# First attention of a gated four-layer block: sums of squared queries on four column blocks of the array, copied and turned

## The chip, the cores and the metric

The kernel runs on one core of a Trainium2 chip. The metric is the device time of one execution in microseconds; the time before is the median of three runs. The five engines of the core (TensorE, VectorE, ScalarE, GpSimd, SyncE) each run their own list of instructions in order and wait for each other by semaphores.

## What is computed

Four layers, each a cross attention and a feed-forward, on x of 8 x 128 rows with 256 features. Each sublayer adds tanh(gate) times its output to x. Only the first attention is touched:

```python
def _L0_xattn_ref(hidden_states, encoder_hidden_states, Wq, Wk, Wv, Wo, gq, gk):
    q = (hidden_states @ Wq).reshape(B, Sq, H, D)
    k = (encoder_hidden_states @ Wk).reshape(B, Skv, H, D)
    v = (encoder_hidden_states @ Wv).reshape(B, Skv, H, D)
    q = rmsnorm(q, gq)
    k = rmsnorm(k, gk)
    ...
```

It has 16 heads of 128. The part that matters is rmsnorm of q: each query of each head is divided by sqrt(mean of its 128 squares + 1e-5). The kernel doesn't divide the queries. It applies the inverse root as a scale inside the exponential of the softmax, and for the maximum that the exponential subtracts.

## The kernel before, in words

The 1024 rows are worked in two chunks of 512 (four batches of 128). Stage n = 2s + c is sublayer s of chunk c, so the first attention is `wide(0)` and `wide(1)`, with s = 0. Each engine has its own `wide`, written out by hand as a loop over steps i, in which several heads are in flight: step i projects the queries of head i, has the scores and sums of squares of head i-1, turns the weights of head i-3, and has the values of head i-4.

TensorE in step i, in this order: the query projection of head i (L519, four passes), the transposes of its keys (L535), the sums of squares of head h = i-1 (L549), its scores (L560), the transposes of the normalised weights of head i-3 (L575), the values of head i-4 (L586). A float32 matmul is two instructions in the profile, a transpose one. After the last head, steps 17 to 19 have the output products (L504), the first of which wait for the last head's sums to be read (L566).

The sums of squares are there on the partitions of the queries. For each of the four batches, the squared queries (features by queries) are the weights and a 128x128 tile of ones is the moving tensor, so all 128 columns of the result hold the same sum:

```python
mm = nc.tensor.matmul(bank[6][:, b * P:(b + 1) * P],
                      q2_ring[h % 2][:, b * P:(b + 1) * P], ones[:, :],
                      start=True, stop=True)
```

ScalarE in step i: copies the queries out of the bank (L1054), squares them (L1058; the next step of TensorE waits for it), copies the turned keys (L1060) and the turned weights (L1067), then takes the four exponentials of head i-1 (L1075), which wait for the negated maximum `nb`.

VectorE in step i, h = i-1: reads one column of each of the four sums and makes `q_var` (L1510, called at L1694); the reciprocal of the softmax sums of head i-2 (L1699); the row maximum of the scores (L1710); waits for `q_root` from GpSimd and makes the negated, scaled maximum (L1514, called at L1714); then, for 24 of the 32 heads (all of chunk 0, heads 0 to 7 of chunk 1), unpacks half a piece of the feed-forward's 4-bit weights (`unpack`, four operations on 128x512); then copies the values of head i-4 out of their bank (L1725). After step 4 come the layer norm statistics of the next stage, after step 8 its normalisation, after step 12 of chunk 0 the angles for a later layer, after step 2 of chunk 1 its rotations.

GpSimd for each head: the scaling of a key four heads ahead (L1323, while there is one), the inverse root of `q_var` (L1338), the normalisation of the weights of the head before (L1353).

Of the kernel before, what the change touches and what calls it, by code (L numbers as in the profile page):

```python
# [31 lines left out]
ALU = mybir.AluOpType  # L32
# [3 lines left out]
P = 128  # L36
B = 8
CB = 4
# [5 lines left out]
HEADS = 16  # L44
# [89 lines left out]
def build(nc, dram, out):  # L134
    with ExitStack() as ctx:
# [5 lines left out]
        def sem(name):  # L141
            sems[name] = ctx.enter_context(nc.semaphore(name))
            return sems[name]

        bank = [ctx.enter_context(nc.psum_tensor(f"bank{i}", [P, 512], F32)) for i in range(8)]
# [3 lines left out]
        ident = consts[:, 0:128]  # L149
# [70 lines left out]
        L2_wvT = split(Bw[:, 5120:6144], "p (h n) -> p h n", h=8)  # L220
        L2_wo = split(Bw[:, 6144:10240], "p (h n) -> p h n", h=HEADS)
        mask_bias = R[:, 0:1024]

        h_ring = ring(S, 1024, 3)
        act_ring = ring(S, 0, 2)
# [96 lines left out]
            sem("p_norm"), sem("pt_mm"), sem("pt_cp"), sem("ot_mm"), sem("ot_cp"))  # L322

        centring, wq_mm, wq_cp = sem("centring"), sem("wq_mm"), sem("wq_cp")
        mask_set, gqk_set, ss_read, q_root = sem("mask_set"), sem("gqk_set"), sem("ss_read"), sem("q_root")

        g_mm, u_mm, g_act, h_done, d_mm = sem("g_mm"), sem("u_mm"), sem("g_act"), sem("h_done"), sem("d_mm")

# [110 lines left out]
        def _(pe):  # L439
# [39 lines left out]
            def wide(n):  # L479
# [30 lines left out]
                for i in range(HEADS + 4):  # L510
# [28 lines left out]
                    if 0 <= h < HEADS:  # L539
                        qT = q_ring[h % 2]  # L540
                        if s == 0:
                            pe.wait_ge(q_sq, base + h + 1)
                            if h == 0:
                                if n:
                                    pe.wait_ge(resid_done, 2 * n - 1)
                            else:
                                pe.wait_ge(ss_read, base + h)
                            for b in range(CB):
                                mm = nc.tensor.matmul(bank[6][:, b * P:(b + 1) * P],  # L549
                                                      q2_ring[h % 2][:, b * P:(b + 1) * P], ones[:, :],  # L550
                                                      start=True, stop=True)
                            mm.then_inc(ss_mm, 1)
                            pe.wait_ge(kT_cp, base + h + 1)
                        else:
                            pe.wait_ge(q_cp, base + h + 1)
                        if h >= 2:
                            pe.wait_ge(ex, base + h - 1)
                        for b in range(CB):
                            keys = heads[:, h, b * P:(b + 1) * P] if s == 0 else ctxT[:, CB * c + b, :]
                            mm = nc.tensor.matmul(bank[2 + h % 2][:, b * P:(b + 1) * P], qT[:, b * P:(b + 1) * P],  # L560
                                                  keys, start=True, stop=True)
                        mm.then_inc(s_mm, 1)
# [7 lines left out]
                    if 0 <= h < HEADS:  # L570
                        pe.wait_ge(p_norm, base + h + 1)
                        if h:
                            pe.wait_ge(pt_cp, base + h)
                        for b in range(CB):
                            mm = nc.tensor.transpose(bank[4][:, b * P:(b + 1) * P],  # L575
                                                     p_ring[h % 4][:, b * P:(b + 1) * P], ident)
                        mm.then_inc(pt_mm, 1)
                    h = i - 4
                    if 0 <= h < HEADS:
                        pe.wait_ge(pt_cp, base + h + 1)  # L580
# [910 lines left out]
        def _(dve):  # L1491
# [17 lines left out]
            def ts(o, a, s1, s2, op0, op1=ALU.bypass):  # L1509
                return nc.vector.tensor_scalar(o, a, s1, s2, op0, op1) if s2 is not None else \  # L1510
                    nc.vector.tensor_scalar(o, a, s1, None, op0)  # L1511
# [162 lines left out]
            def wide(n):  # L1674
# [13 lines left out]
                for i in range(HEADS + 4):  # L1688
                    h = i - 1
                    if 0 <= h < HEADS:  # L1690
                        if s == 0:
                            dve.wait_ge(ss_mm, base + h + 1)
                            ss = bank[6][:, :].rearrange("p (b k) -> p b k", b=CB)[:, :, 0]
                            ts(q_var[:, h % 2, :], ss, 1.0 / P, 1e-5, ALU.mult, ALU.add).then_inc(ss_read, 1)  # L1694
                    h = i - 2
                    if 0 <= h < HEADS:
                        dve.wait_ge(ex, base + h + 1)
                        if s == 0:
                            nc.vector.reciprocal(row_sum[:, h, :], row_sum[:, h, :]).then_inc(rs, 1)  # L1699
                        else:  # L1700
                            link(nc.vector.reciprocal(row_sum[:, h, :], row_sum[:, h, :]))
                            tt(row_sum[:, h, :], row_sum[:, h, :], any_valid[:, CB * c:CB * c + CB], ALU.mult)\
                                .then_inc(rs, 1)
                    h = i - 1
                    if 0 <= h < HEADS:
                        dve.wait_ge(s_mm, base + h + 1)
                        sc = bank[2 + h % 2][:, :]
                        if s != 0:
                            link(tt(sc, sc, mask_bias[:, CT * c:CT * (c + 1)], ALU.add))
                        link(nc.vector.tensor_reduce(neg_max[:, h, :], sc.rearrange("p (b k) -> p b k", b=CB), AX,  # L1710
                                                     ALU.max))
                        if s == 0:
                            dve.wait_ge(q_root, base + h + 1)
                            stt(neg_max[:, h, :], neg_max[:, h, :], -1.0, q_rstd[:, h, :], ALU.mult, ALU.mult)\  # L1714
                                .then_inc(nb, 1)
                        else:
                            ts(neg_max[:, h, :], neg_max[:, h, :], -float(P) ** -0.5, None, ALU.mult)\
                                .then_inc(nb, 1)
                    h = i - 1
                    if s == 0 and 0 <= h < HEADS and HEADS * c + h < 24:  # L1720
                        unpack((HEADS * c + h) // 2, h % 2)
                    h = i - 4
                    if 0 <= h < HEADS:
                        dve.wait_ge(ot_mm, base + h + 1)
                        nc.vector.tensor_copy(heads[:, h, :], bank[5 + 2 * (h % 2)][:, :]).then_inc(ot_cp, 1)  # L1725
                    if i == 4:
                        if n == 0:
                            dve.wait_ge(ld["x1"], 16)
                        moments(n + 1)
                    if i == 8:  # L1730
                        normalise(n + 1)
                    if n == 0 and i == 12:
                        angles()
                    if n == 1 and i == 2:
                        rotations()
                    if n == 9 and i == 10:
                        cast_ff2()
# [569 lines left out]
```

## Time and profile before

| what | us |
|---|---|
| median of 3 runs | 1193.73 (1193.5 to 1198.17) |
| the profiled execution | 1198.73 |
| its span, first to last instruction | 1196.9 |
| TensorE busy | 1055.1 |
| VectorE busy | 751.5 |
| ScalarE busy | 600.5 |
| GpSimd busy | 388.4 |
| mean granted TensorE clock | 0.956 of full speed |

Busy time is the union of an engine's instructions; a busy TensorE is not one at its peak. Times in the rows are in microseconds from the start of the span. A row of the timeline is a run of like instructions: start, duration, engine, line, operation, output<-input, shapes, count, and in brackets how long the engine was idle before it and who ended that. Matmul rows have the used part of the array (rows*columns).

### The profile page before, as it was taken

To read this page: it belongs to the slowest core of one execution; us is meant where nothing else is said; L and a number is where in the kernel's file an instruction comes from. 1 tells how busy PE (TensorE), PEld (TensorE's weight loads), DVE (VectorE), ACT (ScalarE), POOL (GpSimd) and SP (SyncE) were. 2 spreads that over 40 slices of the span, in tenths; PEclk is the share of its full clock that TensorE was granted. 3 is DMA by queue.
4 is the path that set the end of the run, shared out by engine and by line. 5 is a ranking of instruction groups with operands and counts; after the bars stand their busy time and mean duration, and the time that the engine had idled before them with its cause. 6 is when DMAs were issued, how large, how long until landed. Compare 5 with 4: busy or idle time off the path is not lost. (4 is left out here: it accounts for less than half of the span.)

```text
span 1196.9 us, 17925 instructions
## 1 busy us (share of the span) xinstructions
PE 1055.1 (88%) x5996; PEld 797.8 (67%) x5996; DVE 751.5 (63%) x1739; ACT 600.5 (50%) x1982; POOL 388.4 (32%) x429
## 2 busy tenths in 40 slices
PE   6989998899899999477888998997788888799998
PEld 2667865778788887254577987895554555567775
DVE  4588627853267657567766725736775777766645
ACT  5656546574222111476655614631347888654442
POOL 0354303552321001365523301214028777750000
PEclk9999999999999999698989999998987999899899
DMA  8111100010100000300050000002000000000000
GB/s 304 46 37 48 42 0 19 1 29 1 44 1 1 1 1 17 160 1 1 2 201 16 1 1 1 2 1 102 1 1 1 2 2 1 1 1 1 18 1 18
DMA packets 14009, 33.72 MB, mean 28 GB/s; under 512 B 4064, under 2 KB 7776, under 8 KB 12896
## 3 DMA queue, kind: packets, MB, share of 16 engines
q1 hardware_dynamic: 13920, 32.59, 7.8%
q8 instruction: 50, 0.82, 0.3%
q14 instruction: 39, 0.32, 0.1%
HBM read 31.53 MB, written 1.05 MB: 27 GB/s over the span
## 5 line engine op out<-in xcount | busy, mean ns | idle before, releaser
L1249 ACT ACTIVATE S<-bank,n_max 128x128 f32<-128x128 f32 (+1 forms) x384 | 134.2, 400 | 28.1 <-DVE n_max L2069 28.0
L1446 POOL TENSOR_TENSOR S<-S,n_sum 128x512 f32<-128x512 f32 (+2 forms) x104 | 103.3, 1013 | 93.4 <-DVE n_sum L2079 93.2
L504 PE MATMUL bank<-A,H 128*128 128x256 f32 x512 | 114.1, 380 | 1.1 <-DVE q_var L1510 1.1
L1353 POOL TENSOR_TENSOR S<-S,row_sum 128x512 f32<-128x512 f32 x64 | 66.7, 1042 | 138.2 <-DVE row_sum L1507 132.7
L504 PEld LDWEIGHTS bank<-A,H 128*128 128x128 f32 x512 | 96.0, 190 | 15.4 <-issue 1.4
L1249 ACT ACTIVATION_READ_ACCUMULATOR S<-bank,n_max 128x1 f32 x384 | 93.3, 245 | 0.0
L2069 DVE TENSOR_REDUCE n_max<-bank 128x4 f32<-128x512 f32 (+1 forms) x96 | 61.5, 642 | 44.4 <-PE bank L898 43.5
L911 PEld LDWEIGHTS bank<-consts,S 128*128 128x128 f32 (+1 forms) x400 | 45.7, 146 | 63.1 <-POOL S L1446 51.9
L1075 ACT ACTIVATE S<-bank,neg_max,q_rstd 128x128 f32<-128x128 f32 x128 | 57.0, 456 | 55.6 <-DVE neg_max L1514 55.6
L911 PE MATMUL bank<-consts,S 128*128 128x128 f32 (+1 forms) x400 | 64.1, 297 | 21.5 <-POOL S L1446 15.7
L1382 POOL TENSOR_TENSOR H<-A,consts 128x448 f32<-128x448 f32 (+1 forms) x32 | 32.3, 1012 | 143.9 <-DVE w L1909 96.3
L519 PE MATMUL bank<-xT,A 128*128 128x512 f32 x128 | 63.4, 618 | 10.5 <-ACT S L1058 7.9
L1075 ACT ACTIVATE S<-bank,neg_max 128x128 f32<-128x128 f32 x128 | 45.3, 366 | 46.1 <-DVE neg_max L1511 46.1
L586 PE MATMUL bank<-S,ctx_tok 128*128 128x128 f32 x512 | 67.6, 275 | 0.0
L1725 DVE COPY H<-bank 128x512 f32<-128x512 f32 x64 | 44.0, 687 | 36.2 <-PE bank L586 35.6
L1338 POOL TENSOR_TENSOR q_rstd<-q_var,minus_half 128x4 f32<-128x4 f32 x32 | 32.3, 1008 | 94.7 <-DVE q_var L1510 94.7
L586 PEld LDWEIGHTS bank<-S,ctx_tok 128*128 128x128 f32 x512 | 62.6, 192 | 0.2
L1323 POOL TENSOR_TENSOR H<-H,k_ss 128x512 f32<-128x512 f32 x28 | 35.6, 1273 | 82.0 <-DVE k_ss L1514 82.0
L898 PE MATMUL bank<-H,X 32*128 32x512 f32 (+1 forms) x192 | 57.2, 670 | 4.4 <-ACT X L1221 3.9
L709 PE MATMUL bank<-Bw,S 128*128 128x256 f32 x256 | 60.3, 379 | 0.0
L1507 DVE TENSOR_TENSOR S<-bank,H 128x512 f32<-128x512 f32 (+1 forms) x48 | 33.1, 690 | 38.8 <-PE bank L753 37.8
L1054 ACT ACTIVATE S<-bank 128x512 f32<-128x512 f32 x64 | 38.7, 604 | 34.0 <-PE bank L524 26.0
(286 smaller groups left out, 2727.1 us busy)
## 6 DMA issues: line engine op xcount, KB each, us to landing
Bw<-in_L_wo SPq DMA_DIRECT2D x2, 2048.0 KB, 11.9
Bw<-in_moe_w SPq DMA_DIRECT2D x1, 3072.0 KB, 13.8
A<-in_moe_w SPq DMA_DIRECT2D x1, 2992.0 KB, 9.8
A<-in_L_wq SPq DMA_DIRECT2D x1, 2048.0 KB, 12.8
Bw<-in_L_wqT SPq DMA_DIRECT2D x1, 2048.0 KB, 7.6
x_sb<-in_x SPq DMA_DIRECT2D x2, 512.0 KB, 8.9
A<-in_L_wk SPq DMA_DIRECT2D x1, 1024.0 KB, 8.4
Bw<-in_L_wvT SPq DMA_DIRECT2D x1, 1024.0 KB, 5.7
```

Source lines behind the costliest of these rows:

```text
L504: mm = nc.tensor.matmul(bank[6 + b // 2][:, (b % 2) * D:(b % 2 + 1) * D], heads[:, h, b * P:(b + 1) * P], out_w[s][:, h, :], start=(h == 0 ...
L519: mm = nc.tensor.matmul(bank[0][:, :], L0_wq[:, f, i * P:(i + 1) * P], xT[:, c, f, :], start=(f == 0), stop=(f == 1))
L586: mm = nc.tensor.matmul(bank[5 + 2 * (h % 2)][:, b * P:(b + 1) * P], ctx_tok[:, CB * c + b, :], pt_ring[h % 2][:, b * P:(b + 1) * P], star ...
L709: mm = nc.tensor.matmul(bank[6 + b // 2][:, (b % 2) * D:(b % 2 + 1) * D], h_ring[m % 3][0:w, b * P:(b + 1) * P], ff0_down[0:w, m, :], star ...
L898: mm = nc.tensor.matmul(dst[:, 0:w], nqT[bt % 2][rows, f * P:(f + 1) * P], kbd[f][t % 2][rows, 0:w], start=True, stop=True)
L911: mm = nc.tensor.transpose(bank[6 + gi % 2][0:w, u * P:(u + 1) * P], np_ring[gi % 6][:, u * w:(u + 1) * w], ident)
L1075: e = nc.scalar.activation(p_ring[h % 4][:, cols], bank[2 + h % 2][:, cols], ACT.Exp, bias=neg_max[:, h, b:b + 1], scale=q_rstd[:, h, b:b ...
L1249: e = nc.scalar.activation(np_ring[gi % 6][:, cols], bank[2 + gi % 4][:, cols], ACT.Exp, bias=n_max[:, slot, 4 * j + u:4 * j + u + 1], acc ...
L1353: nc.gpsimd.tensor_tensor(v, v, broadcast(row_sum[:, h, :], [P, CB, P]), ALU.mult)\
L1446: nc.gpsimd.tensor_tensor(p, p, broadcast(total, [P, m, w]), ALU.mult).then_inc(n_pn, 1)
L1725: nc.vector.tensor_copy(heads[:, h, :], bank[5 + 2 * (h % 2)][:, :]).then_inc(ot_cp, 1)
L2069: nc.vector.tensor_reduce(top, sc, AX, ALU.max, negate=True).then_inc(n_nb, 1)
```

## The change

The squared queries become the moving tensor and 32 columns of the ones the weights. Each of the four batches writes another block of 32 partitions of bank 6, so the sums stand in rows: partition 32b + r, column t holds the sum of query t of batch b, for each r of 0 to 31. VectorE copies this 128x128 block to `ss_rows` in SBUF. TensorE turns it with one transpose into the next 128 columns of the bank, behind the weights' transposes of its step. VectorE then reads columns 0, 32, 64 and 96 of the turned block and makes `q_var`, now after the row maximum. From head 3 on, VectorE's copy of the values of head h-3 stands between `q_var` and the negated maximum; before, it stood behind the unpack. The last three heads' values are still copied at the old place. The number of sums per head and everything else stay the same.

```diff
--- before.py
+++ after.py
@@ -220,6 +220,7 @@
         L2_wvT = split(Bw[:, 5120:6144], "p (h n) -> p h n", h=8)
         L2_wo = split(Bw[:, 6144:10240], "p (h n) -> p h n", h=HEADS)
         mask_bias = R[:, 0:1024]
+        ss_rows = R[:, 4096:4224]
 
         h_ring = ring(S, 1024, 3)
         act_ring = ring(S, 0, 2)
@@ -322,7 +323,8 @@
             sem("p_norm"), sem("pt_mm"), sem("pt_cp"), sem("ot_mm"), sem("ot_cp"))
 
         centring, wq_mm, wq_cp = sem("centring"), sem("wq_mm"), sem("wq_cp")
-        mask_set, gqk_set, ss_read, q_root = sem("mask_set"), sem("gqk_set"), sem("ss_read"), sem("q_root")
+        mask_set, gqk_set, ss_read, q_root, ss_cp, ss_turn = (
+            sem("mask_set"), sem("gqk_set"), sem("ss_read"), sem("q_root"), sem("ss_cp"), sem("ss_turn"))
 
         g_mm, u_mm, g_act, h_done, d_mm = sem("g_mm"), sem("u_mm"), sem("g_act"), sem("h_done"), sem("d_mm")
 
@@ -546,8 +548,8 @@
                             else:
                                 pe.wait_ge(ss_read, base + h)
                             for b in range(CB):
-                                mm = nc.tensor.matmul(bank[6][:, b * P:(b + 1) * P],
-                                                      q2_ring[h % 2][:, b * P:(b + 1) * P], ones[:, :],
+                                mm = nc.tensor.matmul(bank[6][32 * b:32 * (b + 1), 0:P], ones[:, 0:32],
+                                                      q2_ring[h % 2][:, b * P:(b + 1) * P],
                                                       start=True, stop=True)
                             mm.then_inc(ss_mm, 1)
                             pe.wait_ge(kT_cp, base + h + 1)
@@ -575,6 +577,10 @@
                             mm = nc.tensor.transpose(bank[4][:, b * P:(b + 1) * P],
                                                      p_ring[h % 4][:, b * P:(b + 1) * P], ident)
                         mm.then_inc(pt_mm, 1)
+                    h = i - 1
+                    if s == 0 and 0 <= h < HEADS:
+                        pe.wait_ge(ss_cp, base + h + 1)
+                        nc.tensor.transpose(bank[6][:, P:2 * P], ss_rows, ident).then_inc(ss_turn, 1)
                     h = i - 4
                     if 0 <= h < HEADS:
                         pe.wait_ge(pt_cp, base + h + 1)
@@ -1690,8 +1696,7 @@
                     if 0 <= h < HEADS:
                         if s == 0:
                             dve.wait_ge(ss_mm, base + h + 1)
-                            ss = bank[6][:, :].rearrange("p (b k) -> p b k", b=CB)[:, :, 0]
-                            ts(q_var[:, h % 2, :], ss, 1.0 / P, 1e-5, ALU.mult, ALU.add).then_inc(ss_read, 1)
+                            nc.vector.tensor_copy(ss_rows, bank[6][:, 0:P]).then_inc(ss_cp, 1)
                     h = i - 2
                     if 0 <= h < HEADS:
                         dve.wait_ge(ex, base + h + 1)
@@ -1710,6 +1715,13 @@
                         link(nc.vector.tensor_reduce(neg_max[:, h, :], sc.rearrange("p (b k) -> p b k", b=CB), AX,
                                                      ALU.max))
                         if s == 0:
+                            dve.wait_ge(ss_turn, base + h + 1)
+                            ss = bank[6][:, P:2 * P].rearrange("p (b r) -> p b r", b=CB)[:, :, 0]
+                            ts(q_var[:, h % 2, :], ss, 1.0 / P, 1e-5, ALU.mult, ALU.add).then_inc(ss_read, 1)
+                            if h >= 3:
+                                dve.wait_ge(ot_mm, base + h - 2)
+                                nc.vector.tensor_copy(heads[:, h - 3, :], bank[5 + 2 * ((h - 3) % 2)][:, :])\
+                                    .then_inc(ot_cp, 1)
                             dve.wait_ge(q_root, base + h + 1)
                             stt(neg_max[:, h, :], neg_max[:, h, :], -1.0, q_rstd[:, h, :], ALU.mult, ALU.mult)\
                                 .then_inc(nb, 1)
@@ -1720,7 +1732,7 @@
                     if s == 0 and 0 <= h < HEADS and HEADS * c + h < 24:
                         unpack((HEADS * c + h) // 2, h % 2)
                     h = i - 4
-                    if 0 <= h < HEADS:
+                    if 0 <= h < HEADS and (s != 0 or h >= HEADS - 3):
                         dve.wait_ge(ot_mm, base + h + 1)
                         nc.vector.tensor_copy(heads[:, h, :], bank[5 + 2 * (h % 2)][:, :]).then_inc(ot_cp, 1)
                     if i == 4:
```

## Rows read from the trace of the kernel before

**Rows 1.** The page's first section: busy time, share of the span, instructions
```profile
PE 1055.1 (88%) x5996; PEld 797.8 (67%) x5996; DVE 751.5 (63%) x1739; ACT 600.5 (50%) x1982; POOL 388.4 (32%) x429
```

**Rows 2.** Timeline of VectorE, one step of chunk 0: start, duration, engine, line
```profile
81.96 0.15 DVE L1510 TENSOR_SCALAR q_var<-bank 128x4 f32<-128x4 f32 x1
...
82.11 0.66 DVE L1710 TENSOR_REDUCE neg_max<-bank 128x4 f32<-128x512 f32 x1
83.31 0.92 DVE L1514 SCALAR_TENSOR_TENSOR neg_max<-neg_max,q_rstd 128x4 f32<-128x4 f32 x1 [0.53 <-POOL q_rstd L1338]
84.15 0.41 DVE L1510 TENSOR_SCALAR R<-R 128x512 int32<-128x512 int32 x1
...
86.97 0.69 DVE L1725 COPY H<-bank 128x512 f32<-128x512 f32 x1
87.58 0.15 DVE L1510 TENSOR_SCALAR q_var<-bank 128x4 f32<-128x4 f32 x1
```

**Rows 3.** Timeline of GpSimd in the same step
```profile
82.19 1.01 POOL L1338 TENSOR_TENSOR q_rstd<-q_var,minus_half 128x4 f32<-128x4 f32 x1 [2.34 <-DVE q_var L1510]
83.17 1.04 POOL L1353 TENSOR_TENSOR S<-S,row_sum 128x512 f32<-128x512 f32 x1
```

**Rows 4.** Timeline of VectorE, two successive variances near the end of chunk 0
```profile
129.42 0.15 DVE L1510 TENSOR_SCALAR q_var<-bank 128x4 f32<-128x4 f32 x1
...
134.31 0.15 DVE L1510 TENSOR_SCALAR q_var<-bank 128x4 f32<-128x4 f32 x1
```

**Rows 5.** Timeline of TensorE, the last steps of chunk 1
```profile
248.97 1.98 PE L519 MATMUL bank<-xT,A 128*128 128x512 f32 x4 [1.35 <-ACT S L1058]
...
254.34 1.88 PE L519 MATMUL bank<-xT,A 128*128 128x512 f32 x4
...
256.50 1.06 PE L549 MATMUL bank<-ones,S 128*128 128x128 f32 x8
257.39 1.06 PE L560 MATMUL bank<-H,S 128*128 128x128 f32 x8
...
259.62 1.88 PE L519 MATMUL bank<-xT,A 128*128 128x512 f32 x4
...
275.44 1.06 PE L549 MATMUL bank<-ones,S 128*128 128x128 f32 x8
...
278.55 3.62 PE L504 MATMUL bank<-A,H 128*128 128x256 f32 x16
```

**Rows 6.** Timeline of TensorE in a later attention, around matmuls on column blocks
```profile
1007.19 1.09 PE L911 MATMUL bank<-consts,S 128*128 128x128 f32 x8
1008.21 0.64 PE L934 MATMUL bank<-H 128*32 128x128 f32 x16
1008.79 0.70 PE L898 MATMUL bank<-H,X 32*128 32x512 f32 x2
```

**Rows 7.** Groups of VectorE by line and shape: busy us, mean ns | idle
```profile
L1507 DVE TENSOR_TENSOR H<-bank,sinx 128x128 f32<-128x128 f32 x16 | 4.7, 292 | 0.5
```

**Rows 8.** Timeline of VectorE and GpSimd, the same moment in chunk 1
```profile
254.55 0.69 DVE L1725 COPY H<-bank 128x512 f32<-128x512 f32 x1
...
254.54 1.04 POOL L1323 TENSOR_TENSOR H<-H,k_ss 128x512 f32<-128x512 f32 x1
```

**Rows 9.** Timeline of VectorE in chunk 1, heads 8 and 14
```profile
245.12 0.92 DVE L1514 SCALAR_TENSOR_TENSOR neg_max<-neg_max,q_rstd 128x4 f32<-128x4 f32 x1 [0.53 <-POOL q_rstd L1338]
...
277.63 0.18 DVE L1699 RECIPROCAL row_sum<-row_sum 128x4 f32<-128x4 f32 x1 [0.94 <-ACT S L1075]
```

**Rows 10.** Timeline of ScalarE, from a head's first exponential to the next query copy
```profile
254.63 0.46 ACT L1075 ACTIVATE S<-bank,neg_max,q_rstd 128x128 f32<-128x128 f32 x1 [0.39 <-DVE neg_max L1514]
...
256.39 0.60 ACT L1054 ACTIVATE S<-bank 128x512 f32<-128x512 f32 x1
```

**Rows 11.** Windows: length, busy (x instructions) PE PEld DVE ACT POOL, clock, DMA, GB/s
```profile
220.60:224.00 3.40, 3.40 (x18) 3.40 (x17) 2.80 (x5) 1.91 (x9) 2.69 (x3) 0.50 0.00 0
219.78:225.40 5.62, 5.31 (x29) 5.13 (x30) 4.95 (x9) 3.31 (x12) 3.27 (x3) 0.70 0.00 0
```

## The prediction

> **What bounds the kernel now.** The page's first section comes first: TensorE is busy for 88% of the span, VectorE for 63% [rows 1]. These are averages; the change lies in the 32 head steps of the first attention (two chunks of 16 heads), so I read the timeline there, engine by engine.
>
> VectorE first. In one step with an unpack [rows 2] the variance (q_var, L1510) starts at 81.96, the row maximum (L1710) at 82.11, the negated maximum (L1514) at 83.31, the four unpack operations run from 84.15, the head copy (L1725) starts at 86.97 and the next q_var at 87.58. The step is 5.62 us, and VectorE has one hole in it: 0.53 us before L1514, waiting for GpSimd. GpSimd's rows say why [rows 3]: the root (L1338) starts 0.23 after q_var and takes 1.01. GpSimd's next operation (L1353) starts at 83.17 and ends at 84.21; L1514, on four columns, takes 0.92 and ends at 84.23, with it. So the ring q_var, root, L1514, unpack, copy is what repeats: 1.35 + 0.84 + 2.82 + 0.61. The first three heads of a chunk have no head copy: the same ring without 0.61, 5.01. Steps without a key scaling on GpSimd have a shorter unpack, 4.89 from 129.42 to 134.31 [rows 4].
>
> The unpack ends with 24 heads, so heads 8 to 15 of chunk 1 have none. There TensorE runs without a hole: 5.28 us a step from 254.34 to 259.62 [rows 5]. So 24 heads are set by VectorE and GpSimd, five steps by TensorE (q projections at 248.97 to the last sums of squares at 275.44).
>
> **The change, part by part.**
>
> *TensorE, sums of squares (L549).* Before, eight passes of 0.11: 0.89 from 256.50 to 257.39 [rows 5]. After, the four heads' blocks have 32-column weights and different column blocks. The later attentions run such matmuls (L934, 128*32) [rows 6]: sixteen start at 1008.21 and the next form at 1008.79, 0.58 for four rounds of four, so about 0.11 a round; two rounds then take 0.36 up to the next form. Entering costs too: eight 128-column passes started at 1007.19, which at 0.11 each and 0.05 for the first would end at 1008.12, and L934 starts 0.09 later. So 0.45 replaces 0.89.
>
> The Trainium skill's page "TensorEngine Tiling (Array Packing)", section "Tiling Modes", lets independent column tiles run in parallel and says that a change of mode drains the engine; its "Theoretical Speedup" table gives up to 4x. By 4x alone the part would take 0.22 instead of 0.45, and the total below would be about 1.1 us lower (five TensorE-bound steps); the rows, with their two gaps of 0.09, decide for 0.45.
>
> *TensorE, the added transpose.* One pass, 0.11. It waits for VectorE's new copy, and the value matmuls (L586) and the next q projection are queued behind it. Net in a step set by TensorE: -0.44 + 0.11 = -0.33, so 4.95 instead of 5.28.
>
> *VectorE, the new copy of 128x128 out of the bank.* No row has it. From below 0.15 (q_var, four columns of a bank) [rows 2], from above 0.69 (128x512) [rows 2]; nearest is a 128x128 operation out of a bank, 0.29 [rows 7]. I take 0.29, of which 0.08 overlaps the next instruction, as in rows 2 (0.69 lasting, 0.61 to the next start): 0.21.
>
> *VectorE, the order.* Before, reciprocal and maximum lay behind q_var, in the shadow of the root. Now they lie ahead of it: copy 0.21, reciprocal 0.08, maximum 0.66, its own semaphore 0.04, together 0.99, then q_var. What the root's shadow now covers is the head copy, moved from behind the unpack. From q_var to L1514 it stays 1.35, as the root sets it. New step: 0.99 + 1.35 + 0.84 + 2.82 = 6.00 against 5.62, +0.38. Said as a ledger: +0.21 copy, +0.78 no longer hidden, -0.61 now hidden. For heads 0 to 2 of each chunk there is no head copy to hide: 6.00 against 5.01, +0.99. A copy beside a running GpSimd operation takes 0.69 as elsewhere [rows 8], so I charge nothing for that.
>
> *The cover.* From the start of the new copy, q_var is ready at 0.99. The transpose is ready at 0.29 + 0.08 + 0.28 + 0.04, about 0.7 (0.28: eight passes at 0.11 last 1.06; 0.08 and 0.04 are estimates of the two hand-overs from the starts in rows 2, 3 and 5), so hidden by 0.3. The value matmuls end near 1.6, the head copy then ends near 2.25, and L1514 is due at 2.34: hidden by 0.1, and a further 0.8 late would be taken up by L1353, with whose end L1514 ends anyway. TensorE reaches its transpose about 0.9 before the copy is there (its own step is 4.95 in 6.00), in steps of 5.27 without key scaling about 0.25. If that cover goes, each 0.1 late costs 0.1 on up to 24 steps.
>
> *Sum, chunk 0.* Heads 0 to 2: 3 x 0.99 = 2.97. Heads 3 to 14: 12 x 0.38 = 4.56. Tail: the output matmuls wait for head 15's q_var (L566), now 0.99 later in its step, and stand behind the transpose and head 12's values: +1.2. Together 8.7.
>
> *Sum, chunk 1.* Heads 0 to 2: 2.97; heads 3 to 7: 5 x 0.38 = 1.90; 4.9 so far. Change to TensorE's pace: before, TensorE was a step ahead and the q projection at 248.97 came 3.85 after L1514 at 245.12 [rows 9], 5.2 after q_var. Now TensorE has to do transpose, values (1.4 after the copy's start) and a whole step of 4.95: 6.35, so +1.15. Five steps at -0.33: -1.65. Tail: q_var of head 15 now stands behind the reciprocal of head 14, which waits for ScalarE (0.94 before, at 277.63, where nothing hung on it) [rows 9]; from L1514 of head 14 that is 0.9, then 1.8 of exponentials (254.63 to 256.39) [rows 10], then 0.8 for reciprocal and maximum, while TensorE's own work for the step takes 3.1 (275.44 to 278.55) [rows 5]: an estimate of +1.5. Together 4.9 + 1.15 - 1.65 + 1.5 = 5.9.
>
> Total +14.6. After each chunk the tail is TensorE without a hole (L504 from 278.55), so nothing gives it back. The profiled execution took 1198.73, span 1196.9 and 1.8 around it; it becomes 1213.3. Its time is 5.0 above the median shown, 1193.73; with the same 14.6 the median becomes **1208.3 us**.
>
> **Rivals.**
>
> *The tiles run one after another.* Then the change doesn't do what it says: 0.89 + 0.18 + 0.11 for 0.89, a TensorE step of 5.57. Five steps lose 0.3 instead of winning 0.33 (+3.1), the hand-over and the four steps without key scaling lose 0.3 each (+1.5): 1213. Against it: sixteen L934 in 0.58, where sixteen passes at 0.11 would take 1.8 [rows 6].
>
> *The hand-over is late.* TensorE waits for the copy with values and q projection behind it, VectorE waits for those values ahead of the negated maximum. If L1514 comes 0.5 later on the 26 steps with both: +13, 1221. For it: two waits in a ring that had none. Against: 0.1 and the further 0.8 that L1353 takes up.
>
> *TensorE sets every step (faster).* If VectorE's longer step were hidden behind TensorE, each head would gain 0.33: 32 x 0.33 = 10.6, 1183. It decides if VectorE's step is under 4.95; it is for the eight heads without unpack. Against: VectorE has no hole in rows 2 but the one for GpSimd, and TensorE waits in the same steps.
>
> *The clock falls.* In the window 220.6 to 224.0 the granted clock was 0.50, that is 1.2 GHz, after TensorE had waited for the long layer norm stretch on VectorE [rows 11]. The changed kernel waits there longer, and also at the normalise and angle steps. Four such stretches of 3.4 us that halve work on the path: 4 x 1.7 = +6.8, 1215. Against: the step around it, 219.78 to 225.40, is still 5.62 at a mean clock of 0.70, as VectorE set it [rows 11]. The Trainium skill ("TensorE: Matmul & The Clock Gate", "Why this matters for your kernels") advises against idle gaps between bursts of matmuls; it speaks for this rival, the second row of that group shows a fall without a price.
>
> *Part is given back.* A transfer or a weight preparation later in the kernel isn't delayed and takes 9 or more of the 14.6: 1197 to 1200. Nothing in the tails points to it.
>
> **How the numbers follow.** Forecast 0.72, tiles one after another 0.05, late hand-over 0.07, clock 0.05, TensorE sets every step 0.06, given back 0.05. Half a per cent, about what a measurement of this kernel can tell from no change, is 6.0 us: under 1187.8 faster, over 1199.7 slower. So faster 0.06, same 0.05, slower 0.89. Bounds of the new copy: 0.14 less or 0.40 more on 24 steps, 1205 to 1218. With the estimates of the two tails (together 3.9, perhaps half of it) the low end is 1203; the high end 1218 holds serial tiles and clock too.
>
> **What would show it.** Right: VectorE steps of 6.0 (5.3 without key scaling), still with a wait of about 0.6 before L1514; the new copy near 0.29; the four sums of squares in about 0.25; TensorE waiting before the turn for the copy; TensorE-bound steps near 4.95. Wrong: VectorE waiting for the transpose or for values in most steps (late hand-over), eight spaced passes (serial tiles), steps of 5.6 or less with unpack, or TensorE without a hole in chunk 0.

## The result and the profile after

The changed kernel took 1219.14 us (median of four runs, 1213.95 to 1219.79) against 1195.95 for the kernel before in four runs (1193.5 to 1198.47). The ratio is 1.0172, with an interval of 1.0141 to 1.0204. On the 1193.73 that the forecast started from, this is 1214.3 us. So it is slower, as forecast, by some 20 us rather than 14.6. The profiled execution took 1219.49.

The page's first section, to be read against [rows 1]:

```profile
span 1217.6 us, 18011 instructions
...
PE 1054.3 (87%) x6020; PEld 779.3 (64%) x6028; DVE 764.7 (63%) x1771; ACT 600.4 (49%) x1982; POOL 386.4 (32%) x429
```

The span grew by 20.7 while TensorE's busy time stayed, so what TensorE got is waiting. VectorE has 13.2 more: 9.3 of that is the 32 new copies, which average 291 ns in the groups by line.

The timeline of VectorE shows one step of chunk 0 with an unpack, as [rows 2] do (line numbers are those of the changed kernel, L1520 is the negated maximum):

```profile
89.01 0.99 DVE L1520 SCALAR_TENSOR_TENSOR neg_max<-neg_max,q_rstd 128x4 f32<-128x4 f32 x1
...
92.74 0.29 DVE L1699 COPY R<-bank 128x128 f32<-128x128 f32 x1
92.95 0.17 DVE L1704 RECIPROCAL row_sum<-row_sum 128x4 f32<-128x4 f32 x1
93.03 0.66 DVE L1715 TENSOR_REDUCE neg_max<-bank 128x4 f32<-128x512 f32 x1
93.73 0.16 DVE L1516 TENSOR_SCALAR q_var<-bank 128x4 f32<-128x4 f32 x1
94.36 0.69 DVE L1723 COPY H<-bank 128x512 f32<-128x512 f32 x1 [0.47 <-PE bank L592]
95.01 0.99 DVE L1520 SCALAR_TENSOR_TENSOR neg_max<-neg_max,q_rstd 128x4 f32<-128x4 f32 x1
```

And GpSimd in that step, as [rows 3]:

```profile
93.97 1.01 POOL L1344 TENSOR_TENSOR q_rstd<-q_var,minus_half 128x4 f32<-128x4 f32 x1 [2.73 <-DVE q_var L1516]
94.94 1.04 POOL L1359 TENSOR_TENSOR S<-S,row_sum 128x512 f32<-128x512 f32 x1
```

The forecast's ring is the chain of operations that closes on itself from head to head: variance, root, negated maximum, unpack. What stands in the shadow of the root runs while VectorE would wait for GpSimd anyway. From negated maximum to negated maximum it is 6.00; the step before was 5.62. The copy starts at 92.74, `q_var` 0.99 later, L1520 1.28 after that. The head copy waits 0.47 for the values, but this lies inside the time that GpSimd needs for the root, and L1520 still ends with GpSimd's L1359 (96.00 and 95.98).

The timeline of TensorE: five turns (the new transposes) in chunk 0, then a whole step late in chunk 1 and the first output products, as [rows 5]:

```profile
52.40 0.33 PE L583 MATMUL bank<-consts,R 128*128 128x128 f32 x1 [1.70 <-DVE R L1699]
...
74.82 0.48 PE L583 MATMUL bank<-consts,R 128*128 128x128 f32 x1 [4.97 <-DVE R L1699]
...
93.09 0.33 PE L583 MATMUL bank<-consts,R 128*128 128x128 f32 x1 [0.73 <-DVE R L1699]
...
100.61 0.33 PE L583 MATMUL bank<-consts,R 128*128 128x128 f32 x1 [2.26 <-DVE R L1699]
...
127.73 0.33 PE L583 MATMUL bank<-consts,R 128*128 128x128 f32 x1 [3.20 <-DVE R L1699]
...
128.80 3.58 PE L521 MATMUL bank<-xT,A 128*128 128x512 f32 x4
...
283.92 1.88 PE L521 MATMUL bank<-xT,A 128*128 128x512 f32 x4
285.64 0.60 PE L537 MATMUL bank<-consts,H 128*128 128x128 f32 x4
286.17 0.43 PE L551 MATMUL bank<-S,ones 128*32 128x128 f32 x8
286.53 1.16 PE L562 MATMUL bank<-H,S 128*128 128x128 f32 x8
287.52 0.60 PE L577 MATMUL bank<-consts,S 128*128 128x128 f32 x4
287.96 0.27 PE L583 MATMUL bank<-consts,R 128*128 128x128 f32 x1
288.07 1.06 PE L592 MATMUL bank<-S,ctx_tok 128*128 128x128 f32 x8
288.96 1.88 PE L521 MATMUL bank<-xT,A 128*128 128x512 f32 x4
...
298.71 3.72 PE L506 MATMUL bank<-A,H 128*128 128x256 f32 x16 [1.25 <-DVE q_var L1516]
```

The step that TensorE sets is 5.04 (283.92 to 288.96) instead of 5.28. In chunk 0 TensorE waits ahead of most turns: 0.73 in a plain step (one with an unpack and a head copy and nothing more), 4.97, 2.26 and 3.20 where VectorE also has the layer norm's statistics, its normalisation and the angles to do. It doesn't wait in head 0, nor in the heads that come just behind a fall of the clock (2, 5, 9, 13 and 14). The q projection at 128.80 then takes 3.58 instead of 1.88. The window shows its clock (columns as in [rows 11], granted clock third from the end):

```profile
128.80:132.20 3.40, 3.40 (x6) 1.23 (x5) 3.07 (x6) 1.52 (x7) 1.83 (x2) 0.50 0.03 13
...
45.00:300.00 255.00, 215.71 (x1315) 149.48 (x1314) 173.08 (x383) 142.45 (x409) 93.79 (x89) 0.95 0.08 23
```

The granted clock is 0.50, that is 1.2 GHz, in seven stretches of 3.4 us inside the attention (from 53.7, 74.2, 101.5, 128.8, 145.9, 234.6 and 261.9); before there were two, one of them between the chunks. The mean over the attention is 0.95; in the kernel before it was 0.99, in this window:

```profile
45.00:280.00 235.00, 216.81 (x1284) 166.88 (x1283) 160.84 (x351) 143.41 (x414) 95.15 (x89) 0.99 0.08 25
```

Whole times of single executions differ by several us for the same kernel. So from here on I compare the **attention**: from the start of its first sums of squares to the start of chunk 1's first output products. Before it was 233.1 (45.45 to 278.55), after 253.2 (45.48 to 298.71): +20.1, of the span's 20.7. By chunks, from the first sums to the first output products of each, it is +11.6 and +8.5, where 8.7 and 5.9 were forecast.

### The profile page after: what moved, and what is told of

Read it like the earlier page. It is cut to its first block and busy times, and to the rows that moved or that the text cites. A ratio compares the mean times of both kernels' runs of the same rounds, so it can differ in the third digit from the quotient of the medians.

```text
span 1217.6 us, 18011 instructions
## 1 busy us (share of the span) xinstructions
PE 1054.3 (87%) x6020; PEld 779.3 (64%) x6028; DVE 764.7 (63%) x1771; ACT 600.4 (49%) x1982; POOL 386.4 (32%) x429
## 5 line engine op out<-in xcount | busy, mean ns | idle before, releaser
L1255 ACT ACTIVATE S<-bank,n_max 128x128 f32<-128x128 f32 (+1 forms) x384 | 134.0, 401 | 28.9 <-DVE n_max L2081 28.8
L1359 POOL TENSOR_TENSOR S<-S,row_sum 128x512 f32<-128x512 f32 x64 | 66.5, 1040 | 136.8 <-DVE row_sum L1513 132.3
L521 PE MATMUL bank<-xT,A 128*128 128x512 f32 x128 | 67.4, 653 | 3.2 <-ACT S L1064 1.3
L1124 ACT ACTIVATE S<-bank 128x512 f32<-128x512 f32 x32 | 19.1, 597 | 73.7 <-PE bank L681 73.7
L1060 ACT ACTIVATE S<-bank 128x512 f32<-128x512 f32 x64 | 38.6, 604 | 32.9 <-PE bank L526 26.0
```

Of the source, the lines that this page charges most:

```text
L521: mm = nc.tensor.matmul(bank[0][:, :], L0_wq[:, f, i * P:(i + 1) * P], xT[:, c, f, :], start=(f == 0), stop=(f == 1))
L1255: e = nc.scalar.activation(np_ring[gi % 6][:, cols], bank[2 + gi % 4][:, cols], ACT.Exp, bias=n_max[:, slot, 4 * j + u:4 * j + u + 1], acc ...
L1359: nc.gpsimd.tensor_tensor(v, v, broadcast(row_sum[:, h, :], [P, CB, P]), ALU.mult)\
```

## Experiments

Where a time is given without a ratio, it is that of one execution.

**The sums on column blocks alone.** The turn, the copy and the new order are left out, so the variances are read from the wrong places of the bank; the instructions are otherwise those of the kernel before.

```diff
-mm = nc.tensor.matmul(bank[6][:, b * P:(b + 1) * P],
-                      q2_ring[h % 2][:, b * P:(b + 1) * P], ones[:, :],
+mm = nc.tensor.matmul(bank[6][32 * b:32 * (b + 1), 0:P], ones[:, 0:32],
+                      q2_ring[h % 2][:, b * P:(b + 1) * P],
                       start=True, stop=True)
...
-ss = bank[6][:, :].rearrange("p (b k) -> p b k", b=CB)[:, :, 0]
+ss = bank[6][:, 0:P].rearrange("p (b r) -> p b r", b=CB)[:, :, 0]
```

> The kernel before with the 32-column weights on four column blocks, and nothing else: no copy, no transpose, the old order on VectorE. It leaves out the turning of the sums, so the variances are read from the wrong places. Theory (VectorE and GpSimd set the 24 heads with an unpack): their steps stay at 5.6 us (4.9 without key scaling); only the five steps set by TensorE get shorter, from 5.28 to about 4.93; the span falls by about 2 us, from 1196.9 to about 1195. Rival (TensorE sets every step): all 32 steps shorter by 0.35, the span by 11 us.

Timeline of VectorE, two successive variances in chunk 0, then of TensorE, one step late in chunk 1:

```profile
80.30 0.15 DVE L1510 TENSOR_SCALAR q_var<-bank 128x4 f32<-128x4 f32 x1
...
85.92 0.15 DVE L1510 TENSOR_SCALAR q_var<-bank 128x4 f32<-128x4 f32 x1
```

```profile
256.80 1.88 PE L519 MATMUL bank<-xT,A 128*128 128x512 f32 x4
...
259.05 0.43 PE L549 MATMUL bank<-S,ones 128*32 128x128 f32 x8
259.40 1.16 PE L560 MATMUL bank<-H,S 128*128 128x128 f32 x8
260.40 0.60 PE L575 MATMUL bank<-consts,S 128*128 128x128 f32 x4
...
261.73 1.88 PE L519 MATMUL bank<-xT,A 128*128 128x512 f32 x4
```

The attention was 230.0 (-3.1), the time 1196.23. Steps with an unpack stayed at 5.62 (80.30 to 85.92); steps set by TensorE fell to 4.93. A shorter TensorE is worth something only in the few steps that TensorE sets, so the idea that it sets every step falls. The size is also seen here: a step saves 0.34, not the 0.44 of the forecast. The sums themselves take 0.35 to the next start, but the scores behind them take 1.00 to the next start where they took 0.89 to 0.90.

**The copy alone.** The new copy is added ahead of `q_var`; nothing reads it, and all else is as before.

```diff
 dve.wait_ge(ss_mm, base + h + 1)
+nc.vector.tensor_copy(ss_rows, bank[6][:, 0:P])
 ss = bank[6][:, :].rearrange("p (b k) -> p b k", b=CB)[:, :, 0]
```

> The kernel before with one more VectorE copy of 128x128 out of bank 6 ahead of the variance of each head, read by nobody. Theory (VectorE and GpSimd set the 24 heads): each of their steps is longer by 0.21, from 5.61 to 5.82 and from 4.89 to 5.10; the span longer by about 5 us. Rival (the copy as such costs nothing, the loss comes from TensorE waiting for it and for the clock): steps unchanged, span within 1 us of before.

Timeline of VectorE in chunk 0:

```profile
85.00 0.92 DVE L1515 SCALAR_TENSOR_TENSOR neg_max<-neg_max,q_rstd 128x4 f32<-128x4 f32 x1 [0.53 <-POOL q_rstd L1339]
...
89.28 0.28 DVE L1694 COPY R<-bank 128x128 f32<-128x128 f32 x1
...
90.81 0.92 DVE L1515 SCALAR_TENSOR_TENSOR neg_max<-neg_max,q_rstd 128x4 f32<-128x4 f32 x1 [0.53 <-POOL q_rstd L1339]
```

The step is 5.81 (before 5.62) and the wait for the root is still 0.53. The copy's 0.2 goes into the step one to one, as anything does that stands in this ring outside the root's shadow. Attention 238.0, +4.9; time 1205.53.

**The order alone.** Sums as before, no copy and no turn, but `q_var` behind the row maximum and the head copy behind `q_var`.

```diff
-    dve.wait_ge(ss_mm, base + h + 1)
-    ss = bank[6][:, :].rearrange("p (b k) -> p b k", b=CB)[:, :, 0]
-    ts(q_var[:, h % 2, :], ss, ...).then_inc(ss_read, 1)
...
     link(nc.vector.tensor_reduce(neg_max[:, h, :], ...))
     if s == 0:
+        dve.wait_ge(ss_mm, base + h + 1)
+        ss = bank[6][:, :].rearrange("p (b k) -> p b k", b=CB)[:, :, 0]
+        ts(q_var[:, h % 2, :], ss, ...).then_inc(ss_read, 1)
+        if h >= 3:
+            dve.wait_ge(ot_mm, base + h - 2)
+            nc.vector.tensor_copy(heads[:, h - 3, :], bank[5 + 2 * ((h - 3) % 2)][:, :])\
+                .then_inc(ot_cp, 1)
         dve.wait_ge(q_root, base + h + 1)
...
-    if 0 <= h < HEADS:
+    if 0 <= h < HEADS and (s != 0 or h >= HEADS - 3):
```

> The kernel before with VectorE's new order alone: reciprocal and maximum ahead of the variance, the head copy behind it, with sums of squares, banks and TensorE's order as before. Theory (the ring of VectorE and GpSimd): 0.78 leaves the shadow of the root and 0.61 goes into it, so steps with a head copy go from 5.61 to about 5.78, the first three heads of a chunk from 5.0 to about 5.8; the span longer by about 8 us. Rival (the order costs nothing, the detour over SBUF and TensorE does): steps unchanged.

Timeline of VectorE in chunk 0:

```profile
88.54 0.99 DVE L1514 SCALAR_TENSOR_TENSOR neg_max<-neg_max,q_rstd 128x4 f32<-128x4 f32 x1 [0.52 <-POOL q_rstd L1338]
...
93.07 0.16 DVE L1510 TENSOR_SCALAR q_var<-bank 128x4 f32<-128x4 f32 x1
93.14 0.68 DVE L1712 COPY H<-bank 128x512 f32<-128x512 f32 x1
94.35 0.99 DVE L1514 SCALAR_TENSOR_TENSOR neg_max<-neg_max,q_rstd 128x4 f32<-128x4 f32 x1 [0.52 <-POOL q_rstd L1338]
```

The time was 1209.29. The step is 5.81, +0.19: the reciprocal and the maximum (0.78) come out of the shadow and the head copy (0.61) goes in, +0.17 in the ledger. The total missed what was expected: the attention was 247.1, +14.0, instead of +8. Four places that I had left out of that expectation make up 5.2 of the 6. The variance of the first head of each chunk now stands behind a maximum that waits for the scores: from the first sums to its negated maximum it is 4.00 and 4.20 where it was 2.87 and 2.89 (2.4 together). The others are the change to TensorE's pace in chunk 1 (5.00 between two negated maxima where it was 3.65), the end of chunk 1 (3.93 from head 14's negated maximum to the output products where it was 3.52), and a fall of the clock at 53.6 with a step of 6.78 for 5.80. So the order costs more of the 20 than the copy does, and the fall at 53.6, which the kernel before doesn't have, comes with neither the turn nor the column blocks there.

**The head copy back at its old place.** All of the change, but without the head copy's move.

```diff
-if h >= 3:
-    dve.wait_ge(ot_mm, base + h - 2)
-    nc.vector.tensor_copy(heads[:, h - 3, :], bank[5 + 2 * ((h - 3) % 2)][:, :])\
-        .then_inc(ot_cp, 1)
 dve.wait_ge(q_root, base + h + 1)
...
-if 0 <= h < HEADS and (s != 0 or h >= HEADS - 3):
+if 0 <= h < HEADS:
```

> The changed kernel with VectorE's head copy back behind the unpack, so that the negated maximum waits for no values. Theory (the ring): the copy leaves the shadow of the root, steps with a head copy go from 6.0 to 6.6, 17 of them, about +10 us against the changed kernel, a span near 1228. Rival (the hand-over: the wait for the values ahead of the negated maximum is what costs): steps of 6.0 or less, span as in the changed kernel or below.

Timeline of VectorE in chunk 0:

```profile
90.13 0.99 DVE L1520 SCALAR_TENSOR_TENSOR neg_max<-neg_max,q_rstd 128x4 f32<-128x4 f32 x1 [1.12 <-POOL q_rstd L1344]
...
96.73 0.99 DVE L1520 SCALAR_TENSOR_TENSOR neg_max<-neg_max,q_rstd 128x4 f32<-128x4 f32 x1 [1.12 <-POOL q_rstd L1344]
```

The step is 6.60 and the wait for the root 1.12: the shadow is empty, and the copy's 0.61 stands outside it. Time 1229.74, span 1227.9, attention 262.0 (+28.9). The moved head copy was the part of the change that saved time; the waits that the new hand-over brings cost nothing in these steps.

**TensorE's waits filled.** To see what the clock costs, TensorE does matmuls that nobody reads while it waits for the copy. They go into the bank that the value matmuls overwrite next.

```diff
 if s == 0 and 0 <= h < HEADS:
+    if h >= 1 and HEADS * c + h < 24:
+        if h == 3:
+            pe.wait_ge(resid_done, 2 * n)
+        if h >= 5:
+            pe.wait_ge(ot_cp, base + h - 4)
+        for _ in range({4: 20, 8: 10, 12: 12 if c == 0 else 5}.get(h, 5)):
+            nc.tensor.matmul(bank[5 + 2 * (max(h - 3, 0) % 2)][:, 0:P], ctxT[:, 0, :],
+                             ctxT[:, 1, :], start=True, stop=True)
     pe.wait_ge(ss_cp, base + h + 1)
```

> The changed kernel with idle work on TensorE: ahead of its wait for the copied sums, five matmuls of 128x128 (20 at head 4, 10 at head 8, 12 or 5 at head 12) into the bank that the next values overwrite, for the 23 heads with an unpack behind the first. Theory (the part of the loss that the forecast did not have, about 6 us, comes from the granted clock falling to 1.2 GHz after TensorE's waits): the falls between 45 and 300 us go from seven to two or fewer, the steps of heads 4, 9 and 13 and the first output products of chunk 0 lose their excess, and the time falls by 4 to 6 us, to about 1214. Rival (the excess is the hand-over between VectorE and TensorE): the same falls or none, but the same time, or longer by what the idle work delays.

The falls within the heads are gone (one is left, between the chunks, where the kernel before has one too), but five matmuls in a plain step are too many: steps are 6.16, and the attention is 251.2, +18.0. Time 1215.35, ratio 1.0152 (1.0131 to 1.0174). So fewer of them:

```diff
-        for _ in range({4: 20, 8: 10, 12: 12 if c == 0 else 5}.get(h, 5)):
+        for _ in range({4: 20, 8: 9, 12: 12, 13: 0, 14: 0, 15: 0}.get(h, 3)):
```

> The run with idle work again, with less of it: three matmuls instead of five in a plain step, none in the last three steps of chunk 0, so that TensorE's own work (5.04 plus 0.66 us) stays under VectorE's 6.0. Theory (the excess over the forecast is the clock): the falls before 300 us stay away, the steps are 6.0 and 5.3 again, and at the end of the attention the shift against before is near the forecast's 14.6 to 15.5 instead of 20.3. Rival (the excess is the hand-over): the shift stays at 18 or more with steps as in the changed kernel.

Timeline of TensorE in one step of chunk 0, and the window of the attention:

```profile
91.23 0.83 PE L588 MATMUL bank<-ctxT 128*128 128x128 f32 x6
...
45.00:295.00 250.00, 230.61 (x1522) 168.29 (x1522) 174.50 (x383) 141.30 (x409) 94.15 (x89) 0.99 0.08 23
```

The mean granted clock is 0.99 again and the steps are those that the forecast had (6.00, and 5.28 without key scaling). The attention is 248.9, +15.8, chunk by chunk +9.1 and +6.5. Time 1213.99, ratio 1.0138 (1.0112 to 1.0164). The two ratios' intervals overlap with that of the changed kernel, so by the times alone the gain isn't clear. The steps tell it. Each line gives the time between negated maxima around one fall, in us:

| fall at | heads | changed kernel | filled | difference |
|---|---|---|---|---|
| 53.7 | 1 to 2 | 6.17 | 6.00 | 0.17 |
| 74.2 | 3 to 6 | 22.50 | 22.23 | 0.27 |
| 101.5 | 7 to 10 | 20.17 | 19.53 | 0.64 |
| 128.8 | 12 to 13 | 6.69 | 5.35 | 1.34 |
| 234.6 | 3 to 6 of chunk 1 | 22.53 | 22.24 | 0.29 |
| 261.9 | 7 to 9 of chunk 1 | 14.21 | 12.53 | 1.68 |

Together 4.4, and 253.2 less 248.9 is 4.3. The seventh fall, at 145.9, lies in chunk 0's output products; it isn't priced in the table, as the kernel before has one in the same stretch, at 189.8. A fall takes 1.7 us of TensorE's work (half of 3.4). Amid steps of 6.00 it is mostly taken up, since TensorE needs only 5.04 of them. In steps near TensorE's own length it is paid almost in full. The timeline of VectorE in the changed kernel shows it at head 13, behind the fall at 128.8: the copy waits for the sums, where in the step shown above it doesn't wait at all.

```profile
133.30 0.29 DVE L1699 COPY R<-bank 128x128 f32<-128x128 f32 x1 [0.67 <-PE bank L551]
```

The Trainium skill's page "TensorE: Matmul & The Clock Gate", section "Why this matters for your kernels", advises against idle gaps between bursts of matmuls. The runs agree: two falls before, seven after, one with the gaps filled.

**The good part alone.** If the head copy in the shadow is what saves, the kernel before should gain by it, without sums, copy or turn being touched.

```diff
     if s == 0:
+        if h >= 3:
+            dve.wait_ge(ot_mm, base + h - 2)
+            nc.vector.tensor_copy(heads[:, h - 3, :], bank[5 + 2 * ((h - 3) % 2)][:, :])\
+                .then_inc(ot_cp, 1)
         dve.wait_ge(q_root, base + h + 1)
...
-    if 0 <= h < HEADS:
+    if 0 <= h < HEADS and (s != 0 or h >= HEADS - 3):
```

> The kernel before with one edit: the head copy between the row maximum and the negated maximum, the sums of squares as before. Theory (the ring): reciprocal, maximum and copy together are 1.4, all in the shadow of the root and of the operation behind it; VectorE's step falls from 5.61 to 5.0, below TensorE's 5.28, which then sets most steps: about -5 us, ratio 0.996. Rival (the new wait for the values costs what the move gives): steps of 5.6, ratio 1.00.

Timeline of VectorE, one step of chunk 0, then of TensorE about the same time:

```profile
76.08 0.81 DVE L1514 SCALAR_TENSOR_TENSOR neg_max<-neg_max,q_rstd 128x4 f32<-128x4 f32 x1
...
80.49 0.69 DVE L1715 COPY H<-bank 128x512 f32<-128x512 f32 x1
81.10 0.81 DVE L1514 SCALAR_TENSOR_TENSOR neg_max<-neg_max,q_rstd 128x4 f32<-128x4 f32 x1
```

```profile
80.19 1.88 PE L519 MATMUL bank<-xT,A 128*128 128x512 f32 x4
...
82.34 1.06 PE L549 MATMUL bank<-ones,S 128*128 128x128 f32 x8
83.24 1.06 PE L560 MATMUL bank<-H,S 128*128 128x128 f32 x8
84.13 0.60 PE L575 MATMUL bank<-consts,S 128*128 128x128 f32 x4
...
85.46 1.88 PE L519 MATMUL bank<-xT,A 128*128 128x512 f32 x4
```

The time was 1184.39 (1182.45 to 1188.4), ratio 0.9892 (0.9871 to 0.9913): faster than both kernels. VectorE has no hole left, its step is 5.02 (L1514 again ends with GpSimd's L1353), and TensorE runs without one at 5.27 a step. The attention is 222.0, -11.1. This is better than the 0.996 that was expected, for two reasons. No fall of the clock is left in the attention, and 1.5 of the 11.1 lies between the chunks: from chunk 0's first output products to chunk 1's first sums it is 56.87, where the kernel before, with its fall at 189.8 as TensorE works without a hole, has 58.34. The column blocks with the early copy (the next experiment) have no fall there either, and 56.86. The rest is that I had taken TensorE's 5.28 as the floor of a step. My reading is that TensorE gets ahead in the long steps (layer norm statistics and normalisation on VectorE), and that VectorE's shorter steps then live on that lead: heads 5 and 6 come in steps of 5.02, head 7 in 5.24, and after the next long step it begins again. From a head's first sums to its negated maximum it is 7.92 at head 4, then 6.17, 4.03 and 3.99: the lead is used up by head 6.

**The whole change, with its copy moved too.** The copy of the next head's sums stands ahead of the unpack's last operation, and the variance first in the step again, so that reciprocal and maximum are back in the shadow.

```diff
-def unpack(p, high):
+def unpack(p, high, between):
...
     link(ts(biased, bits, 2.0 ** -120, 2.0 ** 126, ALU.add, ALU.mult))
+    between()
...
+def copy_sums(h):
+    dve.wait_ge(ss_mm, base + h + 1)
+    nc.vector.tensor_copy(ss_rows, bank[6][:, 0:P]).then_inc(ss_cp, 1)
...
         if s == 0:
-            dve.wait_ge(ss_mm, base + h + 1)
-            nc.vector.tensor_copy(ss_rows, bank[6][:, 0:P]).then_inc(ss_cp, 1)
+            if h == 0 or HEADS * c + h > 24:
+                copy_sums(h)
+            dve.wait_ge(ss_turn, base + h + 1)
+            ss = bank[6][:, P:2 * P].rearrange("p (b r) -> p b r", b=CB)[:, :, 0]
+            ts(q_var[:, h % 2, :], ss, ...).then_inc(ss_read, 1)
...
-        unpack((HEADS * c + h) // 2, h % 2)
+        unpack((HEADS * c + h) // 2, h % 2, lambda: copy_sums(h + 1) if h + 1 < HEADS else None)
```

> The changed kernel with the copy of the sums of the next head ahead of the last unpack operation, so that the transpose lies beside that operation, and the variance first in the step again; the head copy stays in the shadow. Theory (the ring): VectorE's step is 0.07 + 0.08 + 0.70 + 0.61, then 0.73 to the end of GpSimd's operation, 2.82 of unpack and 0.21 of copy, 5.2 against 5.61 before; TensorE's 5.04 sets the heads without unpack. About -5 us against before, ratio 0.996. Rival (transpose and hand-over cost by themselves): steps of 5.6 or more, ratio above 1.00.

Timeline of VectorE, one step of chunk 0:

```profile
102.45 0.81 DVE L1520 SCALAR_TENSOR_TENSOR neg_max<-neg_max,q_rstd 128x4 f32<-128x4 f32 x1
...
105.28 0.29 DVE L1697 COPY R<-bank 128x128 f32<-128x128 f32 x1
...
106.20 0.16 DVE L1516 TENSOR_SCALAR q_var<-bank 128x4 f32<-128x4 f32 x1
...
107.67 0.81 DVE L1520 SCALAR_TENSOR_TENSOR neg_max<-neg_max,q_rstd 128x4 f32<-128x4 f32 x1
```

The step is 5.22, 0.78 less than in the changed kernel: exactly the reciprocal and the maximum, back under the root. The time was 1194.4 (1186.52 to 1197.48), ratio 0.9964 (0.9944 to 0.9983), attention 228.8 (-4.3). Of this, 1.5 lies between the chunks, as in the run before. There is still a fall of the clock of 6.8 us at 74.0, with steps of 6.06 and 6.39 behind it, some 2.0 too long together. Against the kernel with the head copy alone the column blocks gained nothing as tried: the attention is 6.8 longer. The fall accounts for 2.0 of that; for the rest my reading is that the copy's 0.20 on VectorE is paid in the many steps that VectorE sets, and the 0.23 that TensorE saves is won only in the few that TensorE sets.

## Why the prediction was right in its sign and some 6 us short

**Right.** VectorE and GpSimd set the 24 heads with an unpack, and the change lengthens that ring: 6.00 forecast and measured. The copy is 0.29 (291 ns over 32). The copy alone, the order alone and the head copy's place each moved the step by about their entry in the ledger (+0.19 for 0.21, +0.19 for 0.17, and 0.60 for 0.61). The hand-over to TensorE and back stays covered in plain steps: the values end 1.62 behind the copy's start (forecast 1.6) and L1520 follows at 2.27 (forecast 2.34). One of the prediction's signs was ill chosen, though. It would have counted "VectorE waiting for values in most steps" against itself. VectorE does wait for them, 0.47 ahead of the head copy, and so the wait of about 0.6 before L1520 that it looked for isn't there in those steps; but L1520 ends with GpSimd all the same, and with that wait taken away (the head copy at its old place) VectorE still waits 1.12 for the root. Nothing is given back later: the shift of 20.1 at the end of the attention is 20.7 at the end of the span.

**Wrong: the clock was left out of the sum.** It was a rival, "the clock falls", with a chance of 0.05 and as another way in which it could go. It came on top of the forecast: 4.3 of the 20.1, against the rival's 6.8. The step that failed is its "against", taken from [rows 11]: a fall without a price, because VectorE set that step. That nearly holds for four of the six priced falls (0.17 to 0.64 each). The other two lie where the forecast itself had TensorE close to setting the pace, at head 13 of chunk 0 and at the change to TensorE's pace in chunk 1, and there TensorE's work at half the clock finds no slack. The places were nearly as the rival had them: five of the six lie in or just behind the statistics, the normalisation and the angles. The one at 53.7 it hadn't named; it comes in the step of head 1, behind a wait of 1.70. The 4.3 is the price in the one execution that was profiled: of the four, three took 1218.79 to 1219.79 at a mean granted clock of 0.949 to 0.951, and one 1213.95 at 0.955.

**Mis-sized: the column blocks.** Forecast 0.45 in place of 0.89. In the rows of the changed kernel the sums take 0.36 to the next start, as forecast, and the entry costs 0.10 (L537 to L551 is 0.53, before a 128-column form it is 0.43) for 0.09; but the scores that follow take 0.99 to the next start instead of 0.89. So 0.34 is saved, and with the turn's 0.11 a TensorE step is 5.04, not 4.95. Over five steps that is -1.2 instead of -1.65. The Trainium skill ("TensorEngine Tiling (Array Packing)", section "Tiling Modes") says that changing the mode drains the engine. The longer starts on the way in (0.10) and behind the way out (0.10 in the scores) agree with it; the second is what the forecast hadn't charged.

**Mis-sized: small terms.** With the clock filled in, the attention is +15.8 for +14.6. I count as the forecast does, by VectorE's first operation of a head, and for chunk 1's end by TensorE's sums:

| part | forecast | filled kernel |
|---|---|---|
| chunk 0, heads 0 to 2 | 2.97 | 3.15 |
| chunk 0, heads 3 to 14 | 4.56 | 4.64 |
| chunk 0, tail | 1.2 | 1.30 |
| between the chunks | 0 | 0.22 |
| chunk 1, heads 0 to 7 | 4.87 | 4.91 |
| chunk 1, change to TensorE's pace | 1.15 | 1.24 |
| chunk 1, five steps of TensorE | -1.65 | -1.18 |
| chunk 1, tail | 1.5 | 1.50 |

So the column blocks are 0.5 of the 1.2, and the rest is in small pieces. (The prediction's 3.9 "of the two tails" holds the change of pace too; the tails alone are 2.7.)

**The other rivals.** The tiles ran side by side (0.36 for eight passes). The hand-over wasn't late in plain steps. TensorE doesn't set every step: it waits ahead of most turns of chunk 0. By the ratio the time, 1214.3, lies in the forecast's range, whose high end was set to hold a clock that falls, though the sum wasn't; the median of these four runs, 1219.14, lies 1.1 above it.

**Open.** Which of TensorE's waits brings on which fall isn't shown apart. Whether the column blocks with the early copy would gain by filling as well wasn't tried.

## What to carry to other kernels

Find the ring that sets the step, and list which operations stand in the shadow of its wait: putting an operation there that needs nothing from the ring (here the head copy, 1% of the kernel, some of it by the clock) was worth more than making work cheaper on an engine that waits anyway. When a change makes TensorE wait longer in each step of a loop, put the clock into the sum as a term of its own, priced by the steps in which TensorE has no slack, rather than as an alternative to the forecast.

## What the runs showed that I had not expected

A fall of the granted clock to 0.50 for 3.4 us cost between 0.2 and 1.7 us, by how far TensorE was from setting the step. The first full-width form behind matmuls on column blocks takes 0.10 longer for its eight passes. And a variant can run below the pace of its busiest engine for a while: VectorE's steps of 5.02 beside TensorE's 5.27, on a lead that the long steps had built up.
